# Three cross attention batches in flight, and projection weights laid out by chunk

**Profiler page.** How to read it: one execution, slowest core, us unless ns; L and a number is a source line. 1 busy time by engine, 2 the same in 40 slices (tenths; PEclk the granted TensorE clock), 3 DMA queues, 4 the chain that set the end, 5 groups by cost and what they waited for, 6 DMA issues and landing times. The chain is left out here.

```text
span 3300.5 us, 61897 instructions
## 1 busy us (share of the span) xinstructions
PE 3042.7 (92%) x22720; PEld 1934.0 (59%) x22720; DVE 1979.9 (60%) x3416; ACT 2018.8 (61%) x5498; POOL 1336.7 (40%) x1426
## 2 busy tenths in 40 slices
PE   3545579999999999999999999999999999999997
PEld 1222256666666666666666666666666666666663
DVE  5566557565666665656666555656666656566652
ACT  2223256766776676676677667667766766766770
POOL 5730035444444444434444444444444444344430
PEclk7666689999999999999999999999999999999999
DMA  8820010000201000100002010002010001000001
GB/s 287 297 95 6 6 40 1 1 1 3 78 1 40 1 3 27 52 12 29 2 3 78 1 40 1 1 3 78 1 40 1 3 27 52 12 29 1 1 1 51
DMA packets 37793, 116.41 MB, mean 35 GB/s; under 512 B 4164, under 2 KB 15616, under 8 KB 29312
## 3 DMA queue, kind: packets, MB, share of 16 engines
q1 hardware_dynamic: 37504, 112.56, 9.8%
HBM read 76.90 MB, written 35.65 MB: 34 GB/s over the span
## 5 line engine op out<-in xcount | busy, mean ns | idle before, releaser
L876 PE MATMUL pj<-wqkv,xs 128*128 128x512 f32 x3456 | 954.7, 417 | 16.4 <-POOL xs L833 16.4
L837 POOL TENSOR_TENSOR qk<-qk,rot_b 128x512 f32<-128x512 f32 x384 | 491.1, 1279 | 1049.1 <-DVE qk L1075 1042.8
L876 PEld LDWEIGHTS pj<-wqkv,xs 128*128 128x128 f32 x3456 | 627.8, 190 | 206.0 <-issue 68.3
L1025 ACT ACTIVATE probs<-sc,nb,rn 128x128 f32<-128x128 f32 x1536 | 680.9, 461 | 34.7 <-DVE nb L1090 33.6
L960 PE MATMUL pj<-xc,ffw 128*128 128x512 f32 x1056 | 498.2, 599 | 3.7 <-DVE xc L1118 3.7
L992 ACT ACTIVATE sq<-pj 128x512 f32<-128x512 f32 x384 | 230.0, 599 | 372.5 <-PE pj L876 372.5
L849 POOL TENSOR_TENSOR probs<-probs,rs 128x512 f32<-128x512 f32 x384 | 397.6, 1041 | 107.6 <-DVE rs L1098 107.5
L844 POOL TENSOR_TENSOR qk<-qk,rn 128x512 f32<-128x512 f32 x192 | 199.3, 1043 | 418.3 <-ACT rn L1009 418.3
L1072 DVE TENSOR_TENSOR rot_b<-pj,table 128x512 f32<-128x512 f32 x384 | 260.6, 679 | 170.0 <-ACT sq L992 168.6
L1087 DVE TENSOR_REDUCE mx<-sc 128x8 f32<-128x1024 f32 x192 | 234.6, 1222 | 197.0 <-PE sc L910 194.8
L940 PE MATMUL pj<-oT,ffw 128*128 128x512 f32 x768 | 337.5, 592 | 0.8 <-DVE oT L1103 0.8
(11 more groups left out here) (162 smaller groups left out, 4323.5 us busy)
## 6 DMA issues: line engine op xcount, KB each, us to landing
parts<-wqkv SPq DMA_DIRECT2D x30, 1024.0 KB, 4.9
wqkv<-parts SPq DMA_DIRECT2D x30, 1024.0 KB, 5.5
ffw<-in_Wqkv SPq DMA_DIRECT2D x36, 512.0 KB, 5.7
ffw<-in_W SPq DMA_DIRECT2D x12, 704.0 KB
ffw<-in_Wo SPq DMA_DIRECT2D x6, 1024.0 KB
ffw<-in_W SPq DMA_DIRECT2D x6, 640.0 KB
x<-in_xT SPq DMA_DIRECT2D x2, 1024.0 KB, 6.5
kept<-x SPq DMA_DIRECT2D x8, 256.0 KB, 2.1
```

What stands on the lines that cost most here:

```text
L837: pool.tensor_tensor(v.qk[:, c, :], v.qk[:, c, :], v.rot_b[:, c % 2, :], ALU.add).then_inc(sum_ready.sem, 1)
L876: mm = pe.matmul(pj[slot][:], v.xs[:, t % 2, xp, k, :], v.wqkv[:, c, wp, k, :], start=(n == 0 and k == 0), stop=(n == 2 and k == KC - 1))
L1025: x = act.activation(v.probs[:, c % 2, n * P:(n + 1) * P], sc[:, e, pair * P:(pair + 1) * P], ACT.Exp, bias=v.nb[:, m, e, pair:pair + 1], ...
```

**Timings so far.**

| | us |
|---|---|
| median of 3 executions | 3303.68 |
| lowest, highest | 3296.36, 3305.57 |
| the profiled execution, its own time | 3302.24 |
| its span in the profile | 3300.5 |
| PE busy | 3042.7 (92%) |
| DVE busy | 1979.9 (60%) |
| ACT busy | 2018.8 (61%) |
| POOL busy | 1336.7 (40%) |

**Reference program.**

```python
# cross attention, per batch (query = layernorm(x), key = value = ctx)
qk = einsum('bhqd,bhkd->bhqk', Q, K)          # 16 heads of 16 features
scores = qk / sqrt(dk)
mean_sim = scores.mean(axis=(-2, -1))
max_sim = scores.max(axis=-1).mean(axis=-1)
probs = softmax(scores)
entropy_proxy = var(probs, axis=-1, ddof=1).mean(axis=-1)
feats = stack([mean_sim, max_sim, entropy_proxy], axis=-1)
hidden = gelu(linear(feats, w1, b1)); hidden = gelu(linear(hidden, w2, b2))
t = exp(clip(linear(hidden, w3, b3), LOG_T_MIN, LOG_T_MAX))[..., None]
attn = softmax(qk / (2.0 * t))
out = linear((attn @ V) merged over heads, Wo, bo)
...
x = x + tanh(g_xattn) * out
y = layernorm(x)
for i in range(6):                             # the layer stack
    y = attn_layer(shift_tokens(y), Wqkv[i], ...) + y
    y = ffn_layer(shift_tokens(y), ...) + y
x = x + tanh(g_ffn) * y
```

**Modification.** The loop over batches becomes straight-line code in 6 steps: in step j every engine works on the front half of batch j (A: up to the statistics), the back half of batch j-1 (S2: temperature, second softmax, transposes) and the output and the following normalisation of batch j-2 (C). `norm_between` goes away. GpSimd multiplies the scores by the temperature, between splits; the mean is no longer subtracted before squaring (the variance comes from the sum of squares). The loads are in three groups with a semaphore each. The host lays out Wqkv so that a chunk is one run of 4 KB per partition (before: two rows of 2 KB).

```diff
-                .rearrange("l (k p) n -> p (l k) n", p=P)).then_inc(whole_in[c % 2].sem, 16)
+                sp.dma_start(v.whole[u % 2], a["Wqkv"][layer, c]).then_inc(whole_in[u % 2].sem, 16)
...
+            def by_temperature(b, t):
+                pool.wait_ge(e_ready.sem, e_ready.at(b, t + 1))
+                d = dm[(b * TILES + t) % RING]
+                pool.tensor_tensor(d, d, bcast(v.temp.unsqueeze(2), (P, XH, CTX)), ALU.mult).then_inc(ds_ready.sem, 1)
+            done = 0
+            for b in range(B):
+                head = 8 if b == 0 else 2
+                for u in range(done, done + head):
+                    split(u)
+                done += head
+                pool.wait_ge(t_ready.sem, t_ready.at(b, 1))
+                for t in range(TILES):
+                    by_temperature(b, t)
+                    more = 2 if t % 2 == 0 else 1
...
+                    for u in range(done, done + more):
+                        split(u)
+                    done += more
...
         # TensorE
+            for j in range(B + 2):
+                A, S2, C = j < B, 0 <= j - 1 < B, 0 <= j - 2 < B
+                if A:
+                    queries(j)
+                if S2:
+                    features(j - 1)
+                if C:
+                    attended(j - 2)
+                if A:
+                    score_means(j)
+                if S2:
+                    hidden(j - 1)
+                if A:
+                    scores(j, 0)
+                if S2:
+                    temperature(j - 1)
+                if C:
+                    output(j - 2)
+                if A:
+                    values(j)
+                    scores(j, 1)
+                if C:
+                    next_mean(j - 2)
+                    next_variance(j - 2)
+                for t in range(TILES):
+                    if A and t + 2 < TILES:
+                        scores(j, t + 2)
+                    if t == 0 and j + 1 < B:
+                        mean(j + 1)
+                        keys(j + 1)
+                    if S2:
+                        turned(j - 1, t)
+                    if t == 2 and j + 1 < B:
+                        variance(j + 1)
...
         # VectorE
-                    dve.tensor_scalar(sums[:, 1, :], sums[:, 0, :], 1.0 / CTX, None, ALU.mult)
-                    dve.tensor_tensor(e, e, bcast(sums[:, 1, :].unsqueeze(2), (P, XH, CTX)), ALU.subtract).then_inc(em_ready.sem, 1)
-                        dve.tensor_tensor(v.dm[:, t, :, :], v.dm[:, t, :, :], bcast(v.temp.unsqueeze(2), (P, XH, CTX)), ALU.mult).then_inc(ds_ready.sem, 1)
+            for j in range(B + 2):
+                A, S2, C = j < B, 0 <= j - 1 < B, 0 <= j - 2 < B
+                if S2:
+                    hidden(j - 1)
+                if A:
+                    less_maximum(j, 0)
+                    score_means(j)
...
+                if S2:
+                    temperature(j - 1)
+                if C:
+                    updated(j - 2)
+                if A:
+                    values(j)
+                    less_maximum(j, 1)
+                if C:
+                    next_centred(j - 2)
+                for t in range(TILES):
+                    if A:
+                        summed(j, t)
+                    if S2:
+                        normalised(j - 1, t)
+                    if A and t + 2 < TILES:
+                        less_maximum(j, t + 2)
+                    if C and t == 0:
+                        next_normed(j - 2)
+                    if A:
+                        squares_summed(j, t)
...
+                if A:
+                    variances(j)
+                if j + 1 < B:
+                    normed(j + 1)
...
         # the host's layout
-    out["Wqkv"], out["Wo"], out["W2"] = (g["L0_ffn_" + n] for n in ("Wqkv", "Wo", "W2"))
+    columns = np.stack([g["L0_ffn_Wqkv"][:, :, o:o + 512] for o in COLUMN], 1)
+    out["Wqkv"] = np.ascontiguousarray(columns.reshape(DEPTH, CHUNKS, KC, P, 512).transpose(0, 1, 3, 2, 4))
```

More of the change, by code:

```diff
@@ L211, in all_loaded @@
-    def all_loaded(eng):
-        eng.wait_ge(loaded.sem, 16 * (len(loads) + 1))
-    with nc.Block() as block:
+    first = [(x[:, k, 0, 1:ROW], a["xT"][:, k, 0, :]) for k in range(KC)] + [(v.mean_w[:], a["mean_w"]),
+             (v.gates[:, 0:1], a["g_xattn"].partition_broadcast(P)), (v.gates[:, 1:2], a["g_ffn"].partition_broadcast(P))]
+    following = [(v.ctxT, a["ctxT"]), (v.xw[1], a["Wk"]), (v.cols, a["cols"]), (v.bmask, a["bmask"]), (v.xw[0], a["Wq"]),
+                 (v.xw[2], a["Wv"]), (v.bv_row, a["bv"].partition_broadcast(P))]
@@ new lines, in tile, with xrow, heads @@
+    def tile(n):
+        return n // TILES, n % TILES
+    def xrow(b, k):
+        return x[:, k, b, 1:ROW]
+    def heads(ap):
+        return ap.rearrange("p a b -> p (a b)").rearrange("p (h c) -> p h c", h=XH)
+    RING = 6
+    order = [(n, c) for n in range(1, DEPTH) for c in range(CHUNKS)] + [(0, c) for c in range(CHUNKS)]
+    with ExitStack() as own, nc.Block() as block:
+        spare = own.enter_context(nc.sbuf_tensor("spare", [P, 2, 512], F32))
+        small = own.enter_context(nc.sbuf_tensor("features", [P, 2 * TILES * 3 * XH + 3 * TILES * XH], F32))
+        feats = [small[:, n * TILES * 3 * XH:(n + 1) * TILES * 3 * XH].rearrange("p (t f h) -> p t f h", t=TILES, f=3) for n in range(2)]
+        o = 2 * TILES * 3 * XH
+        esum, e2sum, einv = [small[:, o + n * TILES * XH:o + (n + 1) * TILES * XH].rearrange("p (t h) -> p t h", t=TILES) for n in range(3)]
+        rsum = [v.wx[:, o:o + 3 * XH].rearrange("p (f h) -> p f h", f=3) for o in (3360, 3408)]
+        dm = [heads(v.oT[:, 2 * t:2 * t + 2, :]) for t in range(TILES)] + [heads(v.table[:]), heads(spare[:])]
+        ex, ey = [heads(v.probs[:]), heads(v.qk[:, 2:4, :])], [heads(v.qk[:, 0:2, :]), heads(v.rot_b[:])]
+        at = [heads(v.v_odd[:, n:n + 1, :]) for n in range(2)]
+        kbd = [v.kT[:, n, :, :].rearrange("p a b -> p (a b)").rearrange("p (m h c) -> p m h c", m=KC, h=8) for n in range(2)]
+        vbd = [z[:].rearrange("p a b -> p (a b)").rearrange("p (r n) -> p r n", r=8) for z in (v.pT, v.sq)]
+        std2, sq2, xc2 = v.gate[:, 1, :], v.xoT, v.ytmp
@@ L228, in parts_to_dram @@
[L228 to L249, removed]
+            for dst, src in first:
+                sp.dma_start(dst, src).then_inc(first_in.sem, 16)
@@ new lines, in _, with load_whole @@
+            for dst, src in following:
+                sp.dma_start(dst, src).then_inc(next_in.sem, 16)
+            for dst, src in rest:
+                sp.dma_start(dst, src).then_inc(rest_in.sem, 16)
+            def load_whole(u):
+                layer, c = order[u]
+                sp.dma_start(v.whole[u % 2], a["Wqkv"][layer, c]).then_inc(whole_in[u % 2].sem, 16)
+            load_whole(0)
+            load_whole(1)
+            for u, (layer, c) in enumerate(order):
+                if u + 2 < len(order) or layer > 0:
+                    sp.wait_ge(parts_ready.sem, parts_ready.at(0, u + 1))
+                if layer > 0:
+                    sp.dma_start(a["parts"][layer:layer + 1, c].rearrange("l p n -> p (l n)"),
+                                 v.wqkv[:, c].rearrange("p a k n -> p (a k n)").bitcast(F32)).then_inc(parts_out[c].sem, 16)
+                if u + 2 < len(order):
+                    load_whole(u + 2)
@@ L258, in _, with split @@
             pool.memset(v.ln8[:], float(np.log(8.0)))
-            pool.memset(v.vbd, 0.0)
-            pool.memset(v.v_even[:, 0, 0:1], 0.0)
+            for n in range(2):
+                pool.memset(vbd[n], 0.0)
             pool.drain().then_inc(setup.sem, 1)
[L263 to L266, removed]
+            def split(u):
+                layer, c = order[u]
+                pool.wait_ge(whole_in[u % 2].sem, 16 * (u // 2 + 1))
+                if u >= CHUNKS:
+                    pool.wait_ge(parts_out[c].sem, parts_out[c].at(u // CHUNKS, 0))
@@ L267, in split @@
                 high, low = v.wqkv[:, c, 0], v.wqkv[:, c, 1]
                 pool.nop().then_inc(part_step.sem, 1)
[L269 to L276, removed]
+                pool.tensor_copy(high, v.whole[u % 2]).then_inc(part_step.sem, 1)
@@ L278, in _, with mean @@
+            for u in range(done, len(order)):
+                split(u)
+            pool.wait_ge(o_full.sem, o_full.at(B - 1, 2))
+            pool.memset(v.v_even[:, 0, :], 0.0).then_inc(setup.sem, 1)
         @block.tensor
         def _(pe):
[L280 to L284, removed]
+            def mean(b):
+                if b == 0:
+                    loaded(pe, first_in, first)
+                if b == 1:
+                    loaded(pe, rest_in, rest)
@@ L296, in _, with variance @@
[L296 to L299, removed]
+            def variance(b):
                 pe.wait_ge(sq_ready.sem, sq_ready.at(b, 1))
@@ L303, in _, with queries @@
                 mm.then_inc(var_ready.sem, 1)
+            def queries(b):
```

(188 more changed lines are left out.)

335 lines of the change are left out of this document (120 added, 215 removed).

**Predicted.** Single-batch chain latency was taken to bound cross attention; with three batches overlapped, opening, rounds and last output put the stack's start near 301 us instead of 435, gaining 134 us: 3,170 us, range 3,130 to 3,215.

**Effect.** Run time went down by 2.9%.

| | before | after |
|---|---|---|
| median, us | 3302.18 (4 runs, 3296.36 to 3305.57) | 3204.84 (4 runs, 3202.66 to 3206.41) |
| ratio of the times | | 0.9707, 95% interval 0.969 to 0.9723 |
| profiled execution: its time, its span | 3302.24, 3300.5 | 3204.82, 3203.0 |
| DVE busy | 1979.9 | 1924.8 |
| POOL busy | 1336.7 | 1364.6 |

The kernel is 97.3 us faster. The forecast was 3,170 us with a range of 3,130 to 3,215: the direction holds and the time lies in the range, but the gain was forecast at 134 us, 37 us too much.

What follows compares the result with a forecast made beforehand.

Steps and rivals of the forecast that it cites:

- The cause of the gain: Cross attention before the layer stack: single-batch chain latency bounds it; overlapping three batches starts the stack near 301 us instead of 435.
- The untouched stack: Layer stack after cross attention: claimed unchanged, only beginning earlier, near 301 us instead of 435, a gain of 134 us.
- The sum over the rounds: Time before the stack: loading and first batch's opening to 60 us, rounds of 54, twice 62, draining 35, last output 28.
- draining round: Cross attention, after the full rounds and before the last output with its normalisation: put at 35 us.
- the size of a round: Full round of overlapped cross attention: about 43 us of VectorE work plus 17 us of bubbles, about 60 us.
- VectorE's work: Per cross attention batch: about 43 us, without temperature product and mean subtraction, with some 2.6 us of normalisation added.
- bubbles: VectorE waits at the batch turn for queries, weighted sum (10.15 us), first scores (3.44), then output projection (3.70): 17 us.
- The way to end slower: GpSimd holds temperature products behind splits waiting for weights, delaying all three batches: rounds about 100 us, kernel about 3,330; slower 0.02.
- The products: Temperature products moved to GpSimd beside the weight splits in cross attention: about 10 us a batch.

**Why the gain came, and why it was 37 us smaller than forecast.**

The forecast was that four batches of cross attention, each bound by the latency of its own chain, would be overlapped, that the stack would begin at 301 us instead of 435, and that the stack itself would not change: 3,170 us against a measured 3204.84 us.

**The cause of the gain was as forecast: overlap.** With everything of the change kept but the batches run one after another, the stack began at 418.6 us and the kernel took 3284.9 us; in the changed kernel it began at 337.9 us. So 80.7 us of the 97.2 us are overlap. The second batch in flight brought 57.2 us, the third 23.5 us: with only two in flight the kernel took 3227.5 us. The other parts of the change together (the product on GpSimd, no subtraction of the mean, loads in three groups, normalisation per batch, the weight layout) brought 16.5 us. 11.8 us of them lie ahead of the first queries, which began at 18.7 us instead of 30.6. These parts were not taken apart, save the layout: with it undone alone the kernel took 3209.55 us, 4.7 us more. Overlap alone, put into the kernel before, was not run.

**The untouched stack: right.** From its first VectorE operation to the end it is 2865.4 us before and 2865.1 us after.

**The sum over the rounds: the opening and the last output nearly right, all between them too short.** Forecast against measured: opening 60 and 60.4 us; second round 54 and 59.4; third 62 and 74.2; fourth 62 and 68.2; draining round 35 and 49.8; last output with its normalisation 28 and 25.9. The misses add up to 36.9 us, which is the miss of the forecast. The two full rounds have 18.4 us of it, the draining round alone 14.8.

**The step that failed is the size of a round, in both of its terms.** A full round was put at 43 us of VectorE's work and 17 us of bubbles (stretches in which VectorE waits), about 60 us; the sum then took 62.
- VectorE's work was put at "about 43 us". The third round has 49.7 us. The work itself was sized well; what the forecast left out is that VectorE's operations are held up while GpSimd works beside them. With 12 weight chunks instead of 36, and none of them split in this round, the same 64 instructions took 44.95 us, 4.7 us less. The two operations that add the output to x still took 1.95 us each in that run while GpSimd multiplied beside them, against 0.69 us in the kernel before with GpSimd idle. Without these 2.5 us it would be some 42.4 us (an estimate from these numbers). So about 7 us of the 49.7 are hold-up, and the product that was moved from VectorE to GpSimd is among its causes. DMA traffic went away together with the splits. That GpSimd and not the DMA made the 4.7 us is argued, from those two operations, which were held up at a DMA share of 0.02.
- The bubbles were put at 17 us, which is the older batch's weighted sum, the first scores and the output projection added up (10.15, 3.44 and 3.70 us). The third round has 74.2 - 49.7 = 24.5 us of idle time. At its turn VectorE waited 7.5, 10.1 and 0.3 us, 17.9 in all, so the number came out there, but by luck. The queries had been named without a price and took 6.6 us; the means of the scores and the small matmuls of the temperature stand in the same queue and were left out; the sum and the scores took only 7.1 and 2.0 us, at the full clock, and the output projection was hidden but for 0.3 us. Cutting the sum from 8 matmuls to 2 shortened the waits by 5.2 us in each of the two full rounds, by 4.4 us in the draining one and by 4.0 us at the last output, 18.7 us in all, and the kernel by 17.4 us to 3187.42 us: the turn lies on the path.
- Not foreseen was a bubble of 5.7 to 6.4 us inside the third, the fourth and the draining round. It belongs to the normalisation of the oldest batch, a chain from TensorE over VectorE to ScalarE and back. It stands ahead of the second softmax in ScalarE's queue, and in the full rounds ahead of the third tile's scores in TensorE's. Moved behind the first exponential on ScalarE alone, the kernel took 3203.59 us, as before the move, and in the third round VectorE waited 4.4 us for TensorE instead.
- The draining round has no front half, and so less work to fill the same waits: VectorE was busy for 22.8 of 49.8 us. It waited 8.7 us behind the weighted sum and 6.1 us for the first exponential, and the two operations that add the output to x took 4.9 us together beside GpSimd instead of 1.3.

**The way to end slower: not seen.** It was that GpSimd holds each product behind splits that wait for weights, to rounds of 100 us. The splits do stand between the products: in the order without overlap it was 26 us from the first product to the last of a batch, with VectorE waiting 5.2 and 6.3 us for two of them. In the overlapped order VectorE itself takes 9 to 12 us per tile of the second softmax and hides it: with the splits taken out of the third round it was only 4.8 us shorter, and its waits were nearly the same. The products were put at about 10 us a batch and took 7.8.

**What to carry to other kernels.**

Where no engine is full and a chain of latencies bounds a stage, overlapping items of the outer loop can pay (here 80.7 us of a stage of 435 us), but a round doesn't shrink to the busy time of its fullest engine: here it was 74.2 us for 49.7. Go through every in-order queue at the turn of the round and add up all that stands ahead of the instruction that feeds the fullest engine, the small pieces too. Price what is held up by a neighbour engine, too: moving work to GpSimd took it off VectorE's list, but VectorE's other operations got longer beside it. And a chain that passes through two in-order queues can keep its wait when it is moved in one of them only; moving it in both was not run here.

**What the runs showed of the hardware.**

**GpSimd slows some VectorE operations and not others.** In the third round of the changed kernel, with GpSimd splitting weights, VectorE's groups are (columns: line, operation, out<-in, count, busy us, mean ns of one):

```profile
L673 DVE SCALAR_TENSOR_TENSOR v_odd<-v_odd,ffw 128x1024 f32<-128x1024 f32 x4 | 5.7, 1417 | 0.1
...
L589 DVE TENSOR_TENSOR kT<-ffw 128x512 f32<-128x512 f32 x2 | 3.4, 1752 | 0.0
L683 DVE TENSOR_TENSOR x<-x,hid 128x512 f32<-128x512 f32 x2 | 3.0, 1524 | 0.0
L628 DVE TENSOR_TENSOR oT<-sc,features 128x1024 f32<-128x1024 f32 x2 | 2.4, 1224 | 0.1
...
L671 DVE TENSOR_SCALAR ffw<-ffw 128x16 f32<-128x16 f32 x4 | 1.6, 400 | 0.1
```

and the same groups where only 12 chunks are split, so that GpSimd is idle by then but for the products, which it does one behind the other while VectorE updates x (L683):

```profile
L673 DVE SCALAR_TENSOR_TENSOR v_odd<-v_odd,ffw 128x1024 f32<-128x1024 f32 x4 | 4.9, 1224 | 0.1
...
L683 DVE TENSOR_TENSOR x<-x,hid 128x512 f32<-128x512 f32 x2 | 3.8, 1954 | 0.0
...
L589 DVE TENSOR_TENSOR kT<-ffw 128x512 f32<-128x512 f32 x2 | 1.3, 683 | 0.0
...
L671 DVE TENSOR_SCALAR ffw<-ffw 128x16 f32<-128x16 f32 x4 | 0.7, 174 | 0.1
```

Operations that read two tensors from SBUF (L589, L673) and a tiny one-input one (L671) are stretched beside the splits, by up to 2.6 times on average, and the copy of the context once from 0.28 to 1.31 us; the subtraction that reads the scores from PSUM (L628, 1.22 us in both) and the reduction (L633, 1.21 us in both) keep their time. L683 is stretched in both: 1.5 us beside splits and products, 1.95 us beside products alone, against 0.69 us in the kernel before with GpSimd idle. The products give way too: 2.1 to 2.3 us there instead of 1.90. The Trainium skill says in "SBUF — State Buffer", section "SBUF: two separate sides", that VectorE and GpSimd lock one pair of ports in turn, for a whole instruction, and that on VectorE's side this concerns operations with two SBUF inputs or in a two-port mode. The trace agrees for the operations with two SBUF inputs; in which mode the copy and L671 run, no run here shows. The Trainium skill's page "Perfetto Trace Analysis", section "Optimizing Scalar/DVE Operations", warns that because of that shared port moving work from VectorE to GpSimd may not help. Here the move took 24.7 us off VectorE over four batches, 6.2 us a round, and with the splits away 2.5 us of the third round came back as hold-up of L683.

**TensorE enters the turn at a low clock.** The queries took 6.61 us in the third round of the changed kernel and 5.4 to 6.2 us in its other rounds. In the kernel before it was 5.87, 6.62, 3.70 and 5.20 us, so a low clock there is nothing new; the 3.70 us were at the full clock:

```profile
237.10:240.60 3.50, 3.50 (x8) 1.36 (x8) 0.00 (x0) 0.69 (x1) 0.00 (x0) 1.00 0.00 0
```

The stretches of the changed kernel say what TensorE did ahead of them: from 163.0 to 193.5 us it was busy for 13.1 of 30.5 us at a granted clock of 0.56, and the queries at 194.0 ran at 0.67; those at 119.9 ran at 0.55, near the lower of the two levels (1.2 GHz), and the sum behind them at 1.00, the upper one (2.4 GHz).

```profile
119.90:126.40 6.50, 6.50 (x10) 2.77 (x10) 0.00 (x0) 0.69 (x1) 0.00 (x0) 0.55 0.12 48
127.10:134.20 7.10, 7.10 (x20) 3.27 (x20) 0.68 (x3) 2.30 (x4) 0.00 (x0) 1.00 0.01 2
...
163.00:193.50 30.50, 13.07 (x33) 7.04 (x32) 29.99 (x37) 13.65 (x20) 18.20 (x10) 0.56 0.76 264
194.00:199.30 5.30, 5.30 (x10) 2.34 (x10) 0.00 (x0) 0.69 (x1) 0.00 (x0) 0.67 0.02 3
```

In the middle of a round VectorE is nearly always busy (29.99 of 30.5 us) and TensorE gets little to do. It then meets its densest stretch slow, just where VectorE waits for it. Against the 3.70 us at the full clock, that is 2.9 us of the wait at the third round's turn.
